# Narrower count windows and a second PSUM bank for the sums in a graph network's tensor pass

## The chip, the cores and the metric

One core of a Trainium2 chip runs the whole kernel in one launch. The metric is device time in microseconds (us), the median of several runs. Engines: PE is TensorE's matmuls, PEld its weight loads, DVE is VectorE, ACT is ScalarE, POOL is GpSimd, SP is SyncE, which only issues DMAs here.

## The reference

Four graph layers over 6250 nodes and 100000 edges (`src`, `dst`, sorted by `dst`), each with a residual and a layer norm. What the change touches is in the first layer, and a matrix that layer builds on the side for the later ones:

```python
x0s, x1s = y0[edge_src], y1[edge_src]                       # rows gathered by source
edge_features = concatenate([mid0a, mid0b, mid1a, mid1b])   # products with edge weights
agg = segment_sum(edge_features, edge_dst, num_segments=N)  # layer 0, the tensor pass
...
msg = z[src]; agg = segment_sum(msg, dst, ...)              # layers 1 and 3
```

Since `dst` is sorted and dense at low nodes (node number grows with the square of the edge's place), a segment sum over the first edges can also be done as a product with a matrix of counts: how many edges go from source s to node d.

## The kernel before

Edges are cut into tiles of 128 and groups of 4 tiles; there are 196 groups. The **tensor pass** (`tensor_pass`, line 1123) takes one group per turn. GpSimd issues four indirect gathers (line 1189), one per tile, into a ring of 4 groups (it waits on `summed` for the group that is 4 back, line 1186). TensorE makes edge weights (lines 1239 and 1249), ScalarE applies SiLU and a scale (lines 1206 and 1214), VectorE multiplies rows and weights into two operands, `prod_a` and `prod_b` (line 1051 and its neighbours), and makes a one-hot of the node within the group (line 1303). TensorE then sums over the edges with 8 + 8 float32 matmuls (line 1272) into the PSUM bank `sums`; VectorE adds the two results to the aggregates (`add_up`, line 1289). VectorE's order in a turn is: operands of group q, then `add_up` of group q-1. TensorE waits for that `add_up` (line 1268) before it writes `sums` for group q, because there is one bank.

Beside it a **count matrix** `dense` is built in the same turns (`LateBuild`, line 2603; share 0 of it, tiles 0 to 467, in turns 0 to 189, so two or three tiles a turn: `turns`, line 2643). Tiles are joined into windows of consecutive tiles. `windows_of` (line 65) picks them by a cost, so that no window needs room for over 30 nodes (`narrow`, line 111); `room_for` gives the width. For each tile VectorE makes a one-hot of (node within the window, block of the source), 49 x width columns (line 2664), and for four tiles at once one of the source within its block (line 2658). TensorE multiplies them into PSUM, at most 512 columns a matmul (line 2685). `counts` holds three banks. At a window's last tile TensorE also adds the last column that the window before left in the stage (line 2680, offset read from SBUF by `position`, line 2636). Then ScalarE evicts the window into a stage of 256 nodes (`evict`, line 2700, activation in line 2718). TensorE may begin the next window when the one before it is evicted (line 2672), ScalarE may evict when its last tile is counted (line 2706). ScalarE takes a turn's evictions after the turn's SiLU and scale. Within a turn TensorE does the tiles up to the first that ends a window ahead of the sums, the others behind them (`cut`, line 1263). A full stage is stored to DRAM by SP (line 2733, 3136 KB); there are 13 such runs of windows in the pass, and two stages.

After the pass, SP loads the node features (`features`, line 1178) once the last stores have landed; the next phase starts with them. The count matrix is read back by the gate pass (line 1418) and by the four sage passes (line 1772) in rows of 768 or 1152 nodes.

Which windows the code makes is worked out from lines 54 to 73 alone. Before: 138 windows in share 0, of 2 to 13 tiles, at most 1470 columns.

Of the kernel before, what the change touches and what calls it, by code (L numbers as in the profile page):

```python
# [28 lines left out]
P = 128  # L29
# [81 lines left out]
NEAR_ENDS, NEAR_WIDTHS = windows_of(0, HOT_TILES, 30)  # L111
# [34 lines left out]
assert SPLIT * SPLIT_COLS * P == BASIS * EDGE_COLS and STACK <= P and BUILD_KEYS <= 3 * 512  # L146
assert 0 <= PAIRED and PAIRED + COLD_GROUPS <= HOT_GROUPS and BLOCKS < COLD_GROUPS
assert min(b - a for a, b in zip(HOT_CUTS, HOT_CUTS[1:])) > 1
# [4 lines left out]
def dense_width(share):  # L153

    return ALLOWED[share] + sum(WIDTHS[w] - 1 for w in SHARES[share][4]) + STAGE_COLS

# [966 lines left out]
def tensor_pass(nc, gathers, name, table, width, idx, rel, iota, bases, aggs, extra):  # L1123

    A = 2
    with Scope(nc, name) as s:
        rows = s.sb("rows", [P, RING, GROUP_TILES, width])
        hot = s.sb("hot", [P, 2, GROUP_TILES, WIN])
        sums = s.ps("sums", [P, 512])
# [102 lines left out]
        def _(pe):  # L1232
# [24 lines left out]
            def body(i):  # L1257
                for h in range(RING):
                    q, r = i * RING + h, h % 2
                    weights(q + 1, (h + 1) % 2)  # L1260
                    hidden_layer(q + LOOK)
                    turn = build.turns(q, BUILD_TURNS)
                    cut = next((n + 1 for n, t in enumerate(turn) if build.ended(t)), len(turn))
                    for t in turn[:cut]:
                        build.products(pe, t)

                    if holds_back(q * n_acc):
                        pe.wait_ge(added, q * n_acc)
                    pe.wait_ge(operands_made, q + 1)
                    for a, prod in enumerate((prod_a, prod_b)):  # L1270
                        for t in range(GROUP_TILES):
                            ins = nc.tensor.matmul(sums[:, a * WIN:(a + 1) * WIN], prod[:, r, t, :], hot[:, r, t, :],  # L1272
                                                   start=(t == 0), stop=(t == GROUP_TILES - 1))
                    ins.then_inc(summed, 1)
                    for t in turn[cut:]:
                        build.products(pe, t)
# [4 lines left out]
        def _(dve):  # L1281
            def add_up(q, start):
# [4 lines left out]
                for a, region in enumerate(aggs):  # L1287
                    into = cols(region, start, REACHES[q])
                    nc.vector.tensor_tensor(into, into, sums[:, a * WIN:a * WIN + REACHES[q]], ALU.add).then_inc(added, 1)  # L1289
# [715 lines left out]
class Far:  # L2005
# [5 lines left out]
    def __init__(self, nc, sb):  # L2011
        self.any, self.group = sb("far_any", [1, 1], I32), sb("far_group", [1, WINDOWS], I32)
# [7 lines left out]
def prep_phase(nc, rel, bases, offsets, key, low, hot_rel, src_idx, wide_iota, far, inputs, ident, loads, pieces, pieces_loaded,  # L2020
               last_loads, rooms):

    with Scope(nc, "prep") as s:
# [47 lines left out]
        def _(dve):  # L2071
# [56 lines left out]
            for _, _, node, _, _, runs in SHARES:  # L2128
                for a, _ in runs[1:]:
                    at = HOT_CUTS[a]  # L2130
                    nc.vector.tensor_scalar(offsets[:, at + 1:at + 2], based[0:1, at:at + 1], float(-node), None, ALU.add)
# [29 lines left out]
            nc.vector.tensor_scalar(far.group[:], count_ps[0:1, 0:WINDOWS], -1.0, 0.0, ALU.add, ALU.max)  # L2161
# [6 lines left out]
            nc.vector.tensor_scalar(far.any[:], top[:], -0.5, None, ALU.is_ge)  # L2168
# [434 lines left out]
class LateBuild:  # L2603


    def __init__(self, nc, s, share, part, key, low, offsets, same, iota, dense, stages, stored, room=None):


        self.key_from, _, _, _, self.windows, self.runs = SHARES[share]
# [57 lines left out]
    def products(self, pe, t):  # L2667
# [8 lines left out]
        if ends and w > self.windows[0]:  # L2676
# [5 lines left out]
                                  start=False, stop=False, skip_group_check=True)  # L2682
        for at in range(0, keys, 512):
            wide = min(512, keys - at)
            ins = self.nc.tensor.matmul(self.counts[:, at:at + wide], self.hot_low[:, (t // G) % 2, t % G, :],  # L2685
                                        self.hot_key[r][:, at:at + wide], start=begins, stop=ends)
# [39 lines left out]
    def store(self, sp, q):  # L2726
# [5 lines left out]
        at = self.position(SP_E, HOT_CUTS[first] + 1, self.most) if q > 0 else 0  # L2732
# [181 lines left out]
def gnn_kernel(nc, inp, out):  # L2914
# [3 lines left out]
    with sbuf:  # L2918
# [10 lines left out]
        offsets = sb("offsets", [1, DENSE_TILES], I32)  # L2929
        iota, ident = sb("iota", [P, WIN]), sb("ident", [P, P])  # L2930
        ones, eps = sb("ones", [P, P]), sb("eps", [P, 1])
        inv_cols = sb("inv_cols", [P, BLOCKS])
        slot_idx = sb("slot_idx", [P, BLOCKS * SLOTS], I32)
        scale, shift = sb("scale", [P, 2]), sb("shift", [P, 2])
# [6 lines left out]
        with Scope(nc, "const") as s:  # L2941
# [3 lines left out]
            def _(dve):  # L2945
                nc.vector.memset(ones[:], 1.0)
                nc.vector.memset(X[:, NP:REGION], 0.0)
                nc.vector.memset(eps[:], EPS)
# [380 lines left out]
```

## Time and profile before

| | us |
|---|---|
| median of 3 runs | 4152.91 (4146.51 to 4159.01) |
| the profiled execution | 4154.11 |
| its span | 4152.2 |
| of the span: PE busy | 3219.9 (78%) |
| DVE busy | 2353.6 (57%) |
| ACT busy | 1233.5 (30%) |
| POOL busy | 2723.6 (66%) |
| tensor pass: first gather starts, last one starts | 115.2, 1166.4 |

Busy times of engines overlap, and a share over the whole span mixes phases with different limits. The mean granted TensorE clock is 0.866 of full speed. Line numbers in the profile are those of the kernel before. A row of a timeline has its start, its duration, engine, line, operation, output and inputs, and in brackets how long the engine was idle before it and which engine's work ended that.

### The profile page before, as it was taken

Reading aid. Unit: us, or ns where it says so; the run is one execution under the profiler, and the core shown is the slowest. Engines: PE = TensorE matmul, PEld = TensorE weight load, DVE = VectorE, ACT = ScalarE, POOL = GpSimd, SP = SyncE. Lnnn points to the kernel's source line nnn. Section 1 sums busy time; section 2 is a strip of 40 time slices with the busy share of each in tenths; the row PEclk is TensorE's granted clock in tenths of the full one; section 3 lists DMA queues with packets and bytes.
Section 4 is the critical chain, followed back from the end, with each engine's and each line's share of the span. In section 5 each row is a group of like instructions: output and inputs, shape, how many; then the busy total and the mean of one; then the engine's idle time right before and its main releaser. Section 6 shows DMA issues by size and latency. Waiting matters only on the chain. (4 is left out here: it accounts for less than half of the span.)

```text
span 4152.2 us, 70522 instructions
## 1 busy us (share of the span) xinstructions
PE 3219.9 (78%) x23509; PEld 2310.3 (56%) x23621; DVE 2353.6 (57%) x7895; ACT 1233.5 (30%) x2805; POOL 2723.6 (66%) x2731
## 2 busy tenths in 40 slices
PE   2688788788878888755544457996999889997997
PEld 2577676666646565533322244664666666775554
DVE  5688788888845677566667672236233333334223
ACT  1333344444524455344322340003111131112112
POOL 1777777777624777457747756653777667775774
PEclk8799999999989999875555568998999999998998
DMA  5432445666754555313344548982999769996996
GB/s 180 111 82 70 99 100 105 118 122 127 124 145 125 128 140 135 81 41 81 81 93 82 111 90 279 282 256 99 307 301 301 245 234 298 309 300 214 294 291 187
DMA packets 522641, 702.45 MB, mean 169 GB/s; under 512 B 70731, under 2 KB 415858, under 8 KB 521382
## 3 DMA queue, kind: packets, MB, share of 16 engines
q1 hardware_dynamic: 414630, 435.93, 38.5%
q0 software_dynamic: 107648, 261.94, 22.6%
q8 instruction: 196, 3.21, 0.3%
q14 instruction: 167, 1.37, 0.1%
HBM read 579.08 MB, written 118.51 MB: 168 GB/s over the span
## 5 line engine op out<-in xcount | busy, mean ns | idle before, releaser
L1786 POOL DMA_INDIRECT pass_rows<-table_sage,src_idx x1040 | 998.0, 960 | 367.7 <-issue 294.0
L1189 POOL DMA_INDIRECT pass_rows<-table_tensor,src_idx x784 | 775.4, 989 | 279.4 <-issue 231.9
L1845 PE MATMUL pass_dense_ps<-x 128*128 128x512 f16 x3528 | 604.7, 328 | 28.4 <-DMA x<-table_sage 26.9
L2770 POOL DMA_INDIRECT sort_rows<-table_sort,slot_idx x392 | 399.6, 1019 | 171.2 <-issue 116.4
L1845 PE MATMUL pass_dense_ps<-rb 128*128 128x512 f16 x2646 | 466.4, 331 | 31.3 <-DMA rb<-table_sage 27.2
L1845 PEld LDWEIGHTS pass_dense_ps<-x 128*128 128x128 bf16 x3528 | 336.0, 98 | 242.0 <-DMA x<-table_sage 28.7
L1432 POOL DMA_INDIRECT pass_rows<-table_gate,src_idx x314 | 332.5, 1059 | 159.8 <-issue 91.5
L1272 PE MATMUL pass_sums_ps<-pass_hot,pass_prod_a 128*128 128x128 f32 x1568 | 240.2, 301 | 167.0 <-DVE rb L1289 165.7
L1845 PEld LDWEIGHTS pass_dense_ps<-rb 128*128 128x128 bf16 x2646 | 229.2, 98 | 236.5 <-DMA rb<-table_sage 33.0
L1916 DVE TENSOR_TENSOR pass_scaled_sums<-pass_sums_ps,rc 128x52 f32<-128x52 f32 (+16 forms) x316 | 57.2, 222 | 517.8 <-PE pass_sums_ps L1879 480.1
L1272 PEld LDWEIGHTS pass_sums_ps<-pass_hot,pass_prod_a 128*128 128x128 f32 x1568 | 211.2, 208 | 213.2 <-DVE rb L1289 199.7
L1206 ACT ACTIVATE pass_hidden<-pass_hidden_ps 100x512 f32<-100x512 f32 x198 | 118.1, 597 | 581.6 <-PE pass_hidden_ps L1239 580.5
L1526 PE MATMUL pass_dense_ps<-pass_weighted,rd 128*128 128x512 f32 (+1 forms) x588 | 234.9, 547 | 70.8 <-DVE pass_weighted L1617 70.7
L1916 DVE TENSOR_TENSOR rb<-pass_sums_ps,rc 128x66 f32<-128x66 f32 (+10 forms) x104 | 24.1, 232 | 404.1 <-PE pass_sums_ps L1879 393.0
L2685 PE MATMUL sort_counts_ps<-sort_hot_key,sort_hot_low 128*128 128x512 bf16 (+4 forms) x323 | 139.3, 567 | 120.8 <-DVE sort_hot_key L2664 88.9
L1272 PE MATMUL pass_sums_ps<-pass_hot,rd 128*128 128x128 f32 x1568 | 230.0, 295 | 0.0
L1249 PE MATMUL pass_weight_ps<-fc,pass_hidden 100*128 100x128 f32 x1576 | 218.9, 284 | 0.0
L1879 PE MATMUL pass_sums_ps<-pass_hot,pass_rows 128*128 128x62 bf16 (+15 forms) x5040 | 199.3, 193 | 24.7 <-issue 14.0
L1272 PEld LDWEIGHTS pass_sums_ps<-pass_hot,rd 128*128 128x128 f32 x1568 | 213.9, 212 | 0.0
L1879 PEld LDWEIGHTS pass_sums_ps<-pass_hot,pass_rows 128*128 128x128 bf16 x5040 | 189.8, 97 | 39.2 <-issue 30.5
L1249 PEld LDWEIGHTS pass_weight_ps<-fc,pass_hidden 100*128 100x128 f32 x1576 | 204.2, 201 | 11.1 <-issue 2.3
L1526 PEld LDWEIGHTS pass_dense_ps<-pass_weighted,rd 128*128 128x128 f32 x588 | 117.2, 210 | 166.3 <-issue 86.5
(391 smaller groups left out, 6403.0 us busy)
## 6 DMA issues: line engine op xcount, KB each, us to landing
rb<-dense SPq DMA_DIRECT2D x196, 288.0 KB
x<-dense SPq DMA_DIRECT2D x294, 192.0 KB
x<-table_sage SPq DMA_DIRECT2D x294, 192.0 KB
dense<-re SPq DMA_DIRECT2D x10, 3136.0 KB, 24.2
rb<-dense SPq DMA_DIRECT2D x98, 309.5 KB
pass_counts<-dense SPq DMA_DIRECT2D x147, 192.0 KB
rb<-table_sage SPq DMA_DIRECT2D x294, 96.0 KB
dense<-x SPq DMA_DIRECT2D x6, 3136.0 KB, 26.3
```

The lines of the kernel that those rows point to most:

```text
L1189: nc.gpsimd.indirect_dma_start(rows[:, h, t, :], None, table, bass.IndirectOffsetOnAxis(ap=idx[:, at:at + 1], axis=0)).then_inc(gathered[h ...
L1206: nc.scalar.activation(hidden[:, q % 2, :], hidden_ps[0:HID, :], ACT.Silu, scale=1.0 / math.sqrt(BASIS)).then_inc(hidden_made, 1)
L1249: ins = nc.tensor.matmul(weight_ps[:, r, t * P:(t + 1) * P], hidden[:, r, t * P:(t + 1) * P], extra["w_fc2"], start=True, stop=True)
L1272: ins = nc.tensor.matmul(sums[:, a * WIN:(a + 1) * WIN], prod[:, r, t, :], hot[:, r, t, :], start=(t == 0), stop=(t == GROUP_TILES - 1))
L1432: nc.gpsimd.indirect_dma_start(rows[:, h, t, :], None, table, bass.IndirectOffsetOnAxis(ap=idx[:, at:at + 1], axis=0)).then_inc(gathered[h ...
L1526: ins = nc.tensor.matmul(dense_ps[:, at:to], messages[:, k, 0:P], weighted[:, n % 2, at:to], start=(b == 0), stop=(b == BLOCKS - 1))
L1786: nc.gpsimd.indirect_dma_start(rows[:, h, t, :], None, table, bass.IndirectOffsetOnAxis(ap=idx[:, at:at + 1], axis=0)).then_inc(gathered[h ...
L1845: ins = nc.tensor.matmul(dense_ps[:, a * bank_cols + at:a * bank_cols + to], table_ring[:, k, from_table:from_table + P], counts_ring[:, k ...
L1879: ins = nc.tensor.matmul(sums[:, r, a * P:a * P + reach], rows[:, h, t, at:at + P], hot[:, r, t, 0:reach], start=(t == 0 and part == 0), s ...
L1916: ins = nc.vector.tensor_tensor(scaled_sums[:, a, 0:reach], sums[:, r, a * P:a * P + reach], cols(inv_count, start, reach), ALU.mult)
L2685: ins = self.nc.tensor.matmul(self.counts[:, at:at + wide], self.hot_low[:, (t // G) % 2, t % G, :], self.hot_key[r][:, at:at + wide], sta ...
L2770: nc.gpsimd.indirect_dma_start(rows[:, b, j, :], None, table, bass.IndirectOffsetOnAxis(ap=slot_idx[:, at:at + 1], axis=0)).then_inc(gathe ...
```

## The change

Share 0's windows are limited to room for 20 nodes. That gives 217 windows, 107 of them of one tile (tiles 361 to 467, widths 12 to 16); the widest needs 980 columns. `counts` shrinks to two banks (its size comes from the widest window) and `sums` gets two, used by turns: TensorE waits for `add_up` of group q-2 where it waited for group q-1. In a window of one tile the carried column opens the accumulation, and the first 49 columns get a matmul of their own. The position of a run in DRAM gets a place of its own in `offsets`, since with one tile per window the neighbouring entry is taken. Some small SBUF tensors are joined. There are still 13 runs. Share 1, built in the sort phases, keeps its windows. A hunk that only renames `eps` is left out.

```diff
--- before.py
+++ after.py
@@ -108,7 +108,7 @@
 COLD_GROUPS = GROUPS - HOT_GROUPS
 NEAR_NODES, LATE_FROM, LATE_TO = 2304, 2204, 3442
 LATE_COLS = LATE_TO - LATE_FROM
-NEAR_ENDS, NEAR_WIDTHS = windows_of(0, HOT_TILES, 30)
+NEAR_ENDS, NEAR_WIDTHS = windows_of(0, HOT_TILES, 20)
 LATE_ENDS, LATE_WIDTHS = windows_of(HOT_TILES, DENSE_TILES, 34)
 HOT_CUTS, WIDTHS = [0] + NEAR_ENDS + LATE_ENDS, NEAR_WIDTHS + LATE_WIDTHS
 GATE_WINDOWS, DENSE_WINDOWS = len(NEAR_WIDTHS), len(WIDTHS)
@@ -143,9 +143,8 @@
 BUILD_KEYS, KEYS = BLOCKS * max(NEAR_WIDTHS), BLOCKS * max(WIDTHS)
 PAIRED = HOT_GROUPS - GROUPS // 2
 UNPAIRED = [*range(PAIRED), *range(PAIRED + COLD_GROUPS, HOT_GROUPS)]
-assert SPLIT * SPLIT_COLS * P == BASIS * EDGE_COLS and STACK <= P and BUILD_KEYS <= 3 * 512
+assert SPLIT * SPLIT_COLS * P == BASIS * EDGE_COLS and STACK <= P and BUILD_KEYS <= 2 * 512
 assert 0 <= PAIRED and PAIRED + COLD_GROUPS <= HOT_GROUPS and BLOCKS < COLD_GROUPS
-assert min(b - a for a, b in zip(HOT_CUTS, HOT_CUTS[1:])) > 1
 assert MOST_TILES * P <= 2048 and KEYS <= 4 * 512
 assert ITERS == BLOCKS and TILES * P >= N_EDGES and REGION >= N_NODES + WIN and CHUNK * CHUNKS == NP
 
@@ -153,6 +152,11 @@
 def dense_width(share):
 
     return ALLOWED[share] + sum(WIDTHS[w] - 1 for w in SHARES[share][4]) + STAGE_COLS
+
+
+def run_offset(share, run):
+
+    return DENSE_TILES + share * len(SHARES[0][5]) + run
 
 
 def window_limits():
@@ -1126,7 +1130,7 @@
     with Scope(nc, name) as s:
         rows = s.sb("rows", [P, RING, GROUP_TILES, width])
         hot = s.sb("hot", [P, 2, GROUP_TILES, WIN])
-        sums = s.ps("sums", [P, 512])
+        sums = s.ps("sums", [P, 2, 512])
         beside = s.ps("beside", [P, 512])
         y_ea1 = beside[:, 0:2 * GROUP_TILES * MUL].rearrange("p (t c u) -> p t c u", c=2, u=MUL)
         ea_at = 2 * GROUP_TILES * MUL
@@ -1264,12 +1268,12 @@
                     for t in turn[:cut]:
                         build.products(pe, t)
 
-                    if holds_back(q * n_acc):
-                        pe.wait_ge(added, q * n_acc)
+                    if holds_back((q - 1) * n_acc):
+                        pe.wait_ge(added, (q - 1) * n_acc)
                     pe.wait_ge(operands_made, q + 1)
                     for a, prod in enumerate((prod_a, prod_b)):
                         for t in range(GROUP_TILES):
-                            ins = nc.tensor.matmul(sums[:, a * WIN:(a + 1) * WIN], prod[:, r, t, :], hot[:, r, t, :],
+                            ins = nc.tensor.matmul(sums[:, r, a * WIN:(a + 1) * WIN], prod[:, r, t, :], hot[:, r, t, :],
                                                    start=(t == 0), stop=(t == GROUP_TILES - 1))
                     ins.then_inc(summed, 1)
                     for t in turn[cut:]:
@@ -1286,7 +1290,7 @@
                     dve.wait_ge(added, q * n_acc)
                 for a, region in enumerate(aggs):
                     into = cols(region, start, REACHES[q])
-                    nc.vector.tensor_tensor(into, into, sums[:, a * WIN:a * WIN + REACHES[q]], ALU.add).then_inc(added, 1)
+                    nc.vector.tensor_tensor(into, into, sums[:, q % 2, a * WIN:a * WIN + REACHES[q]], ALU.add).then_inc(added, 1)
 
             def keep_beside(q):
                 return nc.vector.tensor_copy(ea_beside[:, q % 2, :], cols(extra["edge_attr"], q * GROUP_TILES * 4, GROUP_TILES * 4))
@@ -2009,7 +2013,8 @@
 
 
     def __init__(self, nc, sb):
-        self.any, self.group = sb("far_any", [1, 1], I32), sb("far_group", [1, WINDOWS], I32)
+        found = sb("far_found", [1, 1 + WINDOWS], I32)
+        self.any, self.group = found[:, 0:1], found[:, 1:1 + WINDOWS]
         self.shift = sb("far_shift", [P, WINDOWS])
         self.gathered = [nc.alloc_semaphore(f"far_gathered{k}", at) for k, at in enumerate((250, 228))]
         self.missed = sb("far_missed", [P, DENSE_TILES], BF16)
@@ -2125,10 +2130,11 @@
                         nc.vector.tensor_scalar(offsets[:, at + 1:to], based[0:1, at + 1:to], based[0:1, at:at + 1], None,
                                                 ALU.subtract)
             after(nc.vector.tensor_tensor(place, dst[:, 0:DENSE_TILES], based, ALU.subtract))
-            for _, _, node, _, _, runs in SHARES:
-                for a, _ in runs[1:]:
-                    at = HOT_CUTS[a]
-                    nc.vector.tensor_scalar(offsets[:, at + 1:at + 2], based[0:1, at:at + 1], float(-node), None, ALU.add)
+            for share, (_, _, node, _, _, runs) in enumerate(SHARES):
+                for q, (a, _) in enumerate(runs):
+                    at, to = HOT_CUTS[a], run_offset(share, q)
+                    if q > 0:
+                        nc.vector.tensor_scalar(offsets[:, to:to + 1], based[0:1, at:at + 1], float(-node), None, ALU.add)
             nc.vector.tensor_copy(low, low_part)
             nc.vector.tensor_copy(block_f, block_part)
             nc.vector.tensor_scalar(under, place, -1.0, -1.0, ALU.mult, ALU.add)
@@ -2158,14 +2164,14 @@
             assert done == prep_steps
             dve.wait_ge(counted, 1)
 
-            nc.vector.tensor_scalar(far.group[:], count_ps[0:1, 0:WINDOWS], -1.0, 0.0, ALU.add, ALU.max)
+            nc.vector.tensor_scalar(far.group, count_ps[0:1, 0:WINDOWS], -1.0, 0.0, ALU.add, ALU.max)
             after(nc.vector.tensor_copy(last[:], base_ps[:, 0:WINDOWS]))
             nc.vector.tensor_scalar(none[:], last[:], 0.0, -float(after_all_nodes()), ALU.is_equal, ALU.mult)
             after(nc.vector.scalar_tensor_tensor(off[:], last[:], -1.0, starts[:], ALU.add, ALU.subtract))
             nc.vector.tensor_tensor(far.shift[:], off[:], none[:], ALU.add)
             dve.wait_ge(turned, 1)
             after(nc.vector.reduce_max(top[:], most_ps[:, 0:P], mybir.AxisListType.X))
-            nc.vector.tensor_scalar(far.any[:], top[:], -0.5, None, ALU.is_ge)
+            nc.vector.tensor_scalar(far.any, top[:], -0.5, None, ALU.is_ge)
 
         @block.tensor
         def _(pe):
@@ -2606,6 +2612,7 @@
     def __init__(self, nc, s, share, part, key, low, offsets, same, iota, dense, stages, stored, room=None):
 
 
+        self.share = share
         self.key_from, _, _, _, self.windows, self.runs = SHARES[share]
         self.part, self.first, self.end = part, self.runs[part[0]][0], self.runs[part[1] - 1][1]
         self.stored, self.offsets, self.same = stored, offsets, same
@@ -2679,11 +2686,12 @@
             offset = self.position(PE_E, HOT_CUTS[w], self.columns(self.run_of(w - 1)) - 1)
             self.nc.tensor.matmul(self.counts[:, 0:BLOCKS], self.same,
                                   stage[:, :, bass.ds(offset, 1)].rearrange("p b d -> p (b d)"),
-                                  start=False, stop=False, skip_group_check=True)
-        for at in range(0, keys, 512):
-            wide = min(512, keys - at)
-            ins = self.nc.tensor.matmul(self.counts[:, at:at + wide], self.hot_low[:, (t // G) % 2, t % G, :],
-                                        self.hot_key[r][:, at:at + wide], start=begins, stop=ends)
+                                  start=begins, stop=False, skip_group_check=not begins)
+        alone = begins and ends and w > self.windows[0]
+        cuts = [0] + [BLOCKS] * alone + [*range(512, keys, 512), keys]
+        for at, to in zip(cuts, cuts[1:]):
+            ins = self.nc.tensor.matmul(self.counts[:, at:to], self.hot_low[:, (t // G) % 2, t % G, :],
+                                        self.hot_key[r][:, at:to], start=begins and not (alone and at == 0), stop=ends)
         ins.then_inc(self.counted, 1)
 
     def stage_turn(self, q, count):
@@ -2729,7 +2737,7 @@
         sp.wait_ge(self.evicted, end - self.first)
         if q > 0:
             sp.wait_ge(self.stored[(q - 1) % n], 16 * ((q - 1) // n + 1))
-        at = self.position(SP_E, HOT_CUTS[first] + 1, self.most) if q > 0 else 0
+        at = self.position(SP_E, run_offset(self.share, q), self.most) if q > 0 else 0
         sp.dma_start(self.dense[:, :, bass.ds(at, self.columns(q))].rearrange("b p d -> p b d"),
                      self.staged(q)).then_inc(self.stored[q % n], 16)
 
@@ -2926,12 +2934,12 @@
         rel = sb("rel", [P, TILES + GROUP_TILES])
         src_idx = sb("src_idx", [P, TILES], I32)
         bases = sb("bases", [1, GROUPS + 2], I32)
-        offsets = sb("offsets", [1, DENSE_TILES], I32)
+        offsets = sb("offsets", [1, DENSE_TILES + sum(len(share[5]) for share in SHARES)], I32)
         iota, ident = sb("iota", [P, WIN]), sb("ident", [P, P])
-        ones, eps = sb("ones", [P, P]), sb("eps", [P, 1])
+        ones, small = sb("ones", [P, P]), sb("small", [P, 5])
+        eps, scale, shift = small[:, 0:1], small[:, 1:3], small[:, 3:5]
         inv_cols = sb("inv_cols", [P, BLOCKS])
         slot_idx = sb("slot_idx", [P, BLOCKS * SLOTS], I32)
-        scale, shift = sb("scale", [P, 2]), sb("shift", [P, 2])
         stats = sb("stats", [P, BLOCKS * 6])
         chunk_halves = [stats[:, m * CHUNKS * 6:(m + 1) * CHUNKS * 6] for m in range(2)]
 
```

## Rows read from the trace of the kernel before

**Rows 1.** The page, its first line.
```profile
span 4152.2 us, 70522 instructions
```

**Rows 2.** The gathers of line 1189: the page's part 5.
```profile
L1189 POOL DMA_INDIRECT pass_rows<-table_tensor,src_idx x784 | 775.4, 989 | 279.4 <-issue 231.9
```

**Rows 3.** The same line by itself: min/median/max ns, then who it waited for.
```profile
L1189 POOL DMA_INDIRECT pass_rows<-table_tensor,src_idx x784: 938/944/2128, 115.2 to 1166.4; - x196
...
  PE pass_sums_ps L1272: 44.9, 23
```

**Rows 4.** Stretches of the tensor pass, gathers alone: us, POOL busy (count), clock, DMA.
```profile
132.00:542.00 410.00, 305.55 (x315) 0.92 0.37 85
542.00:914.00 372.00, 276.24 (x276) 0.93 0.55 110
914.00:1156.00 242.00, 172.13 (x173) 0.92 0.73 132
```

**Rows 5.** Waits in the tensor pass: us in total, times, longest us.
```profile
DVE pass_dot L1051 <- DMA pass_rows<-table_tensor,src_idx: 177.7, 72, 11.3
PE pass_sums_ps L1272 <- DVE rb L1289: 165.7, 72, 11.1
```

**Rows 6.** Timeline (start us, us, engine, line): a store of dense, a late gather.
```profile
192.93 0.40 SPq L2733 DMA_DIRECT2D dense<-re  x1
...
214.01 0.94 POOL L1189 DMA_INDIRECT pass_rows<-table_tensor,src_idx  x1 [3.28 <-PE pass_sums_ps L1272]
```

**Rows 7.** Timeline: a gather's descriptors beside the one-hots of line 2664.
```profile
939.67 1.35 POOL L1189 DMA_INDIRECT pass_rows<-table_tensor,src_idx  x1 [0.30 <-issue]
...
940.11 1.27 DVE L2664 TENSOR_SCALAR more_hot_keys<-rc,rd 128x1470 bf16<-128x1470 f16 x2
```

**Rows 8.** One-hots of line 2664 by width: count, busy us, mean ns.
```profile
L2664 DVE TENSOR_SCALAR rc<-rc,rd 128x1274 bf16<-128x1274 f16 x38 | 21.4, 587 | 0.0
...
L2664 DVE TENSOR_SCALAR rc<-rc,rd 128x686 bf16<-128x686 f16 x24 | 9.4, 415 | 0.0
```

**Rows 9.** Timeline of TensorE in one turn with three tiles of width 30.
```profile
943.58 1.05 PE L1249 MATMUL pass_weight_ps<-fc,pass_hidden 100*128 100x128 f32 x8
...
945.32 0.24 PE L2680 MATMUL pass_counts_ps<-re,rd 128*128 x1
...
946.02 1.05 PE L1272 MATMUL pass_sums_ps<-pass_hot,pass_prod_a 128*128 128x128 f32 x8
...
948.08 0.80 PE L2685 MATMUL pass_counts_ps<-more_hot_keys,rc 128*128 128x512 bf16 x3
...
948.71 1.05 PE L1249 MATMUL pass_weight_ps<-fc,pass_hidden 100*128 100x128 f32 x8
```

**Rows 10.** Timeline: evictions of a window, and TensorE before and after one.
```profile
461.13 0.75 ACT L2718 ACTIVATE re<-pass_counts_ps 128x686 f32 x1
...
1141.50 0.10 PEld L2680 LDWEIGHTS pass_counts_ps<-re,rd 128*128 128x128 bf16 x1 [0.23 <-issue]
...
1141.57 0.72 PE L2685 MATMUL pass_counts_ps<-more_hot_keys,rc 128*128 128x512 bf16 x3
...
1142.72 1.26 ACT L2718 ACTIVATE re<-pass_counts_ps 128x1274 f32 x1 [1.84 <-PE pass_counts_ps L2685]
...
1144.03 0.33 PEld L2685 LDWEIGHTS pass_counts_ps<-more_hot_keys,rc 128*128 128x128 bf16 x3 [0.99 <-ACT re L2718]
```

**Rows 11.** Timeline: eight matmuls of line 1272 after a short and a long idle.
```profile
404.02 1.16 PE L1272 MATMUL pass_sums_ps<-pass_hot,pass_prod_a 128*128 128x128 f32 x8 [0.96 <-DVE rb L1289]
...
804.58 2.08 PE L1272 MATMUL pass_sums_ps<-pass_hot,pass_prod_a 128*128 128x128 f32 x8 [4.88 <-DVE rb L1289]
```

**Rows 12.** Timeline: the last store of dense, and the phase after the pass.
```profile
1151.77 0.41 SPq L2733 DMA_DIRECT2D dense<-re  x1
...
1195.88 1.83 PE L2421 MATMUL tpost_acc_ps<-x,wsc 128*128 128x448 f32 x2 [10.40 <-PEq L238]
```

**Rows 13.** The page's part 5: the products that read dense again.
```profile
L1845 PE MATMUL pass_dense_ps<-x 128*128 128x512 f16 x3528 | 604.7, 328 | 28.4 <-DMA x<-table_sage 26.9
```

More of the change, by code:

```diff
@@ L2947, in _ @@
                 nc.vector.memset(X[:, NP:REGION], 0.0)
-                nc.vector.memset(eps[:], EPS)
+                nc.vector.memset(eps, EPS)
                 nc.vector.memset(rel[:, TILES:], -1.0)
```

## The prediction

> **What bounds the kernel now.** The change works inside the tensor pass (some 1050 of the span's 4152.2 us [rows 1, 3]), so I read that pass. First the group of its gathers on the page: 784 of them, 775.4 us busy and 279.4 us idle before them, nearly all "issue" [rows 2]. Busy and idle together are 1054.8 us, the pass itself: GpSimd paces it. The median gather takes 944 ns [rows 3] and the usual gap is 0.30 us [rows 7], so four of them need 4 x 1.244 = 5.0 us a group, and 784 need 975 us. That is a floor this change doesn't touch. Above it lie about 80 us: gathers that last longer (989 mean against 944 median, 784 x 0.045 = 35 us) and waits for the sums (44.9 us in 23 [rows 3], of which 23 x 0.3 is ordinary gap: 38 us).
>
> Then the stretches: 315 gathers in 410 us, 276 in 372, 173 in 242, or 1.30, 1.35 and 1.40 us each [rows 4]. The last stretch is turns 147 to 189, where the change makes windows of one tile.
>
> Then the waits. "PE waited 165.7 us for L1289" [rows 5] looks like what the second bank removes. It isn't: in VectorE's order `add_up` follows the operands of the group that TensorE wants, and these wait for gathers (177.7 us [rows 5]). The row names only what came last. The two additions take some 0.25 us behind the operands; that much TensorE can gain a turn, and where GpSimd sets the pace nothing follows from it.
>
> The waits that do cost come 20 us behind a store of `dense`: a store is issued at 192.93, landings fall late, by up to 11.3 us [rows 5], the ring of four groups hides most of that, and GpSimd loses 3.28 - 0.30 = 3 us at 214.01 [rows 6]. There are 13 stores before and after.
>
> **The change part by part.** The sum is made against the profiled execution's 4154.1 us, 1.2 above the median of 4152.9.
>
> *Narrower one-hots.* By lines 54 to 73 the columns of share 0 fall from 458,738 to 354,662. Tiles 0 to 193 stay as they are, tiles 194 to 360 fall by 22%, tiles 361 to 467 by 45% (135,338 to 74,284, a mean of 1265 to 694). VectorE gains 587 - 415 = 172 ns a tile there [rows 8], 0.42 us a turn of 2.46 tiles; it has slack at GpSimd's pace, so directly nothing. Indirectly: a gather lasted 1.35 us beside such one-hots, not 0.94 [rows 7], and 35 us went that way in all. In the middle stretch the excess is 276.24 - 276 x 0.944 = 15.7 us [rows 4]; one-hots fall by about a fifth: -3 us. In the last stretch, by the same working 8.8 us, I count it below. The Trainium skill ("SBUF — State Buffer", "Who interferes with whom") says that whichever of the two engines comes second is fully blocked for the other's whole instruction; by that rule the saving would follow the one-hots' time or more, some -5 in place of -3, and the one row above has the gather 0.41 us longer beside 1.27 us of one-hots, less than full blocking.
>
> *Second bank for sums.* Where GpSimd waits for sums behind a store, the sums now start 0.25 us earlier; about 8 such places ahead of the last stretch: -2 us. A lighter VectorE and TensorE catch up sooner: -1 us, the small waits of under 2 us among the 23.
>
> *One-tile windows (turns 147 to 189).* One turn of TensorE with three wide tiles lasts 948.71 - 943.58 = 5.13 us [rows 9]. In it a tile of 1470 columns takes 0.63 (948.08 to 948.71), a tile with a carry 0.70 (945.32 to 946.02), so the carry 0.07; the sums take 2.06 (946.02 to 948.08), the weights and the hidden layer 945.32 - 943.58 - 0.63 = 1.11. After: 694 columns are 0.30, the carry comes with every tile, and the 49 columns apart are priced like it: 0.44 a tile. Three tiles 3.17 + 1.32 = 4.5 us, two tiles 4.05: 0.5 us less work than before. Against it stands a new chain. The next tile is the next window and must wait for ScalarE: from the end of a product (1142.29) to the eviction 0.43, the eviction of 686 columns 0.75, from its end to TensorE 0.05, and 0.23 for reading the offset when TensorE's queue has run dry [rows 10]: 1.46 us. The first tile of a turn has 1.11 us of weights as cover and waits 0.4. The second is behind the sums (2.06) and waits for nothing to speak of. The third has no cover: 1.5. Of the 43 turns 20 have three tiles: 6.4 us; 23 have two: 4.45. Mean 5.35, over GpSimd's 5.0. TensorE becomes the bound here: 43 x 5.35 = 230, plus one late landing of 11 us [rows 5] until GpSimd is a ring ahead; after that the stores are hidden. 241 against 242 now [rows 4]: -1 us. Queued behind the waiting third tile are the weights of the group after next, then ScalarE's scale and VectorE's product; these have a turn of slack.
>
> *79 more evictions and offsets.* ScalarE: half busy, nothing beside the chain above. In the middle stretch 21 more windows, one end a turn mostly, behind the sums: nothing; without that cover 1.5 us each in the 11 turns that have three tiles and two ends, 16 us, the range's upper part.
>
> *Tail.* The last store is issued at 1151.77 and the next phase starts at 1195.88 [rows 12], 44 us after, the same for both. *Preparation:* the same instructions, a smaller iota load, nothing. *Row pitch of dense:* 3154 to 3447 nodes of 2 bytes, neither a round number. Its readers wait 26.9 us for DMA beside 604.7 us of products [rows 13]: between -5 and +20 us; I take 0, the pieces being as long as before.
>
> Sum: -3 - 2 - 1 - 1 = -7; with 1.2 off for the median, **4145 us**.
>
> **The rivals.**
> *A: the evictions hide and both engines catch up.* If a tile's eviction is over when TensorE wants it, the last stretch runs at 5.0 x 43 = 215 plus 5 stores x 3 plus 5 for long gathers = 235, -7 in place of -1, and the middle's waits halve, -4 more: 4135. For it: TensorE and VectorE each have 0.4 to 0.5 us less a turn. Against it: 1.46 us of chain with no cover.
> *B: the second bank gives back what the wait row shows.* It can give no more than GpSimd's floor: 1054 - 975 = 79 us, 4075. Against it: 165.7 is VectorE waiting for rows.
> *C (slower): the third tile's wait brings the clock down.* With 0.96 us idle eight matmuls took 1.16 us, with 4.88 us idle 2.08 [rows 11], which is the 1.2 GHz level after 2.4. If idle times of 1.5 us are enough, each three-tile turn pays for its sums twice, 1.7 us more: 20 x 1.7 = 34, and 4180. It decides from where between 0.96 and 4.88 us the clock falls. The Trainium skill ("TensorE: Matmul & The Clock Gate", "A second HAM failure mode: psum-queue depth-cycling") tells of a kernel whose short idles between groups of matmuls made the clock swing; by it this case would come true, by the first of the two rows not.
> *D: the new pitch of dense slows its readers:* +15, 4160.
> *E: nothing changes,* GpSimd alone sets the pace: 4153.
>
> **How the numbers follow.** Under 0.3% (12.5 us) a measurement of this kernel can't tell from no change, so the line is 4140.5 and 4165.5. The forecast has 0.46 (4133 to 4158), A 0.22, B 0.04, C 0.17, D 0.05, E 0.06. Faster: A, B and 0.06 of the forecast's low end, 0.32. Slower: C, 0.02 of D, 0.03 for chains longer than priced, 0.22. Same: 0.46. The range leaves out B and the outer ends of A and C: 4126 to 4180.
>
> **What would show it.** Right: gathers still 944 ns at the median; waits of TensorE for ScalarE's evictions in turns 147 to 189, near 1.5 us, some 20 of them; GpSimd's waits for sums there many and short, not five long ones; gathers' mean nearer 980. Wrong: this stretch at 235 us or less (A), eight matmuls of 2 us after short idles (C), a pass shorter by over 20 us (B), or a difference behind the pass (D).

## The result and the profile after

| | before | after |
|---|---|---|
| median of the runs side by side, us | 4154.02 (4 runs) | 4184.55 (4 runs, 4182.56 to 4199.4) |
| ratio, 95% interval | | 1.0084 [1.006, 1.0107] |
| the profiled execution, us | 4154.11 | 4199.4 |
| its span, us | 4152.2 | 4196.8 |
| tensor pass, first of `tpost` starts at | 1195.88 [rows 12] | 1229.61 |

The change makes the kernel slower by 0.6 to 1.1%. The forecast was 4145 and its range ended at 4180: both are wrong. The profiled execution is itself 15 us above the other three runs after the change; of the 44.6 us between the spans 33.7 are there when the tensor pass hands over, and these are what is explained here. The other 11 lie in later phases, which do the same work in both: they took 2956.3 us before and 2967.2 after, and between 2947.6 and 2969.4 in the profiled executions of the experiments below, so this is within what executions differ by.

The page's part 5 has the gathers and the products of the sums, after the change (busy us, mean ns, idle before them and who ended it):

```profile
L1193 POOL DMA_INDIRECT pass_rows<-table_tensor,src_idx x784 | 765.7, 977 | 318.6 <-issue 229.4
...
L1276 PE MATMUL pass_sums_ps<-pass_hot,pass_prod_a 128*128 128x128 f32 x1568 | 239.5, 301 | 169.9 <-DVE ra L1293 143.9
```

Against [rows 2] the gathers are 9.7 us shorter in all, as the narrower one-hots were to make them, and wait 39.2 us longer. "issue" (229.4 against 231.9) is unchanged, so the added idle time is waiting for sums (44.9 us before [rows 3], 86.4 after). TensorE's wait for VectorE's additions is still there with two banks.

The stretches of the pass, after (us, POOL busy and count, clock, DMA share, GB/s), to set beside [rows 4]:

```profile
133.00:545.00 412.00, 311.98 (x323) 0.95 0.36 84
545.00:913.00 368.00, 267.36 (x271) 0.91 0.56 112
913.00:1188.00 275.00, 166.04 (x172) 0.88 0.62 116
```

The first is 2 us longer, the second 4 us shorter, and the third, turns 147 to 189 with their one-tile windows, goes from 242 to 275 us. **The whole loss is in those 43 turns.** In them the gathers are not the limit any longer: 166 us busy of 275.

The waits of that stretch, after (us in total, times, longest):

```profile
PEld pass_counts_ps L2687 <- issue: 91.7, 71, 6.5
POOL pass_rows L1193 <- PE pass_sums_ps L1276: 65.8, 22, 9.3
DVE re L1055 <- ACT pass_weight_ps L1218: 52.9, 32, 6.6
ACT re L2726 <- PE pass_counts_ps L2693: 50.6, 31, 3.3
ACT x L2726 <- PE pass_counts_ps L2693: 47.6, 30, 3.2
```

and the same view before, from 914 to 1156:

```profile
POOL pass_rows L1189 <- PE pass_sums_ps L1272: 20.3, 10, 4.3
...
ACT x L2718 <- PE pass_counts_ps L2685: 15.0, 6, 8.4
...
ACT re L2718 <- PE pass_counts_ps L2685: 11.3, 9, 1.8
```

GpSimd's wait for sums goes from 20.3 to 65.8 us. The two rows of line 2726 show ScalarE waiting 98 us for products of counts (26 before), while line 2687, the product that takes over the last column of the window before (the carry), shows TensorE waiting 91.7 us in 71 places. Each waits for the other: a ring of two engines, not a busy one. "issue" on line 2687 is mostly the same wait, seen by the weight load after the offset has been read.

A timeline of TensorE and ScalarE shows one turn of each kind and then what the clock does (start, duration, idle before in brackets):

```profile
1027.80 1.09 PE L1253 MATMUL pass_weight_ps<-fc,pass_hidden 100*128 100x128 f32 x8
...
1029.63 0.25 PE L2687 MATMUL pass_counts_ps<-x,rd 128*128 x1 [0.52 <-ACT x L2726]
...
1031.84 0.24 PE L2687 MATMUL pass_counts_ps<-x,rd 128*128 x1
...
1031.90 0.48 PE L2693 MATMUL pass_counts_ps<-rc 128*128 128x49 bf16 x3
1032.81 0.75 ACT L2726 ACTIVATE x<-pass_counts_ps 128x686 f32 x1 [1.46 <-PE pass_counts_ps L2693]
1034.03 0.10 PEld L2687 LDWEIGHTS pass_counts_ps<-x,rd 128*128 128x128 bf16 x1 [1.98 <-issue]
1034.04 0.24 PE L2687 MATMUL pass_counts_ps<-x,rd 128*128 x1 [1.66 <-ACT x L2726]
...
1034.42 1.09 PE L1253 MATMUL pass_weight_ps<-fc,pass_hidden 100*128 100x128 f32 x8
...
1036.24 0.24 PE L2687 MATMUL pass_counts_ps<-x,rd 128*128 x1 [0.52 <-ACT x L2726]
...
1036.63 1.09 PE L1276 MATMUL pass_sums_ps<-pass_hot,pass_prod_a 128*128 128x128 f32 x8
...
1038.92 1.09 PE L1253 MATMUL pass_weight_ps<-fc,pass_hidden 100*128 100x128 f32 x8
...
1045.24 0.25 PE L2687 MATMUL pass_counts_ps<-x,rd 128*128 x1 [1.66 <-ACT x L2726]
...
1045.62 1.09 PE L1253 MATMUL pass_weight_ps<-fc,pass_hidden 100*128 100x128 f32 x8
...
1047.57 1.98 PE L1276 MATMUL pass_sums_ps<-pass_hot,pass_prod_a 128*128 128x128 f32 x8
```

The carries start at 1029.63, 1031.84, 1034.04 and 1036.24: one tile every 2.20 us, whether weights, sums or nothing lie between. From one carry to the next is one link of a serial chain. The products end at 1032.38, the eviction starts 0.43 later and takes 0.75, the next carry's weights load 0.47 after its end (1033.56 to 1034.03), and carry and products take 0.55. A turn with three tiles is three links (1027.80 to 1034.42: 6.62 us), a turn with two is two (4.50). In the third link nothing covers TensorE's 1.66 us. In the link with the sums, from 1029.63 to 1031.84, TensorE is never idle: its own work (carry, products, sums) takes the same 2.20 us, so there the chain and the work are equally long.

After a second such idle time, at 1045.24, the next eight matmuls of the sums take 1.98 us, not 1.09: the 1.2 GHz level. Over the 43 turns the granted clock is 0.88, before 0.92; each microsecond at 1.2 GHz counts as one with 0.5, so 2 x (1 - clock) summed over slices of 1 us gives 68 us at the low level, before 37. By the trace's record of the granted clock it falls 15 times in these turns, each time right behind, or in, an idle time of TensorE of 1.57 us or more; before, it falls five times, behind idle times of 3.95 to 7.30 us, and there is no idle time between 1 and 3.9 us. Not every such idle time brings a fall: behind those that begin at 1032.4 (1.66 us), 1070.3 (1.67) and 1113.7 (1.84) the clock stays.

The turns of TensorE, from weights to weights, in turns 147 to 188 (worked out from the weight loads of lines 1249 and 1253):

| | before | after |
|---|---|---|
| 23 turns with two tiles, median, mean | 4.61, 5.60 | 5.66, 5.92 |
| 19 turns with three tiles, median, mean | 5.13, 5.79 | 6.88, 7.08 |
| us at the low clock, turns 147 to 189 | 37 | 68 |

The Trainium skill ("TensorE: Matmul & The Clock Gate", "A second HAM failure mode: psum-queue depth-cycling") describes a kernel in which short idle times between groups of matmuls came often enough to make the clock swing. This trace agrees: the third links' idle times of 1.57 to 1.96 us did.

The store of a full stage shows in the chain too. One is issued at 997.80, and behind it:

```profile
998.59 0.48 PE L2693 MATMUL pass_counts_ps<-more_hot_keys,rc 128*128 128x49 bf16 x3
1000.09 0.74 ACT L2726 ACTIVATE x<-pass_counts_ps 128x686 f32 x1 [2.14 <-issue]
1001.95 0.10 PEld L2687 LDWEIGHTS pass_counts_ps<-x,rd 128*128 128x128 bf16 x1 [3.22 <-issue]
```

ScalarE starts 1.02 us behind the product's end, not 0.43, and the carry's load 1.12 us behind the eviction's end, not 0.47: this link lasts 3.44 us. The first whole link behind each of the first four of the five stores of this stretch is like it (1.02 to 1.06 and 1.08 to 1.12), and the second nearly; at the fifth the emptying of a stage, below, hides it. Both hand-overs read an offset from SBUF; that this read is what the store slows was not tried.

### The profile page after: what moved, and what is told of

Its sections match the earlier page's. It is cut to its first block and busy times, and to the rows that moved or that the text cites. A ratio compares the mean times of both kernels' runs of the same rounds, so it can differ in the third digit from the quotient of the medians.

```text
span 4196.8 us, 70978 instructions
## 1 busy us (share of the span) xinstructions
PE 3218.5 (77%) x23556; PEld 2302.3 (55%) x23557; DVE 2331.5 (56%) x7895; ACT 1266.7 (30%) x2884; POOL 2708.3 (65%) x2731
## 5 line engine op out<-in xcount | busy, mean ns | idle before, releaser
L1193 POOL DMA_INDIRECT pass_rows<-table_tensor,src_idx x784 | 765.7, 977 | 318.6 <-issue 229.4
L1276 PE MATMUL pass_sums_ps<-pass_hot,pass_prod_a 128*128 128x128 f32 x1568 | 239.5, 301 | 169.9 <-DVE ra L1293 143.9
L2693 PE MATMUL sort_counts_ps<-sort_hot_key,sort_hot_low 128*128 128x512 bf16 x340 | 145.8, 569 | 121.1 <-DVE sort_hot_key L2671 92.2
```

The costliest lines, as they stand in the source:

```text
L1193: nc.gpsimd.indirect_dma_start(rows[:, h, t, :], None, table, bass.IndirectOffsetOnAxis(ap=idx[:, at:at + 1], axis=0)).then_inc(gathered[h ...
L1276: ins = nc.tensor.matmul(sums[:, r, a * WIN:(a + 1) * WIN], prod[:, r, t, :], hot[:, r, t, :], start=(t == 0), stop=(t == GROUP_TILES - 1))
L2693: ins = self.nc.tensor.matmul(self.counts[:, at:to], self.hot_low[:, (t // G) % 2, t % G, :], self.hot_key[r][:, at:to], start=begins and ...
```

## The experiments

Below, "147 to 189" is the time from turn 147's to turn 190's addition in the profiled execution: 241.3 us before, 274.3 after. The theory after the result: the chain of evictions paces the late turns, its uncovered link brings the clock down, and the second bank does nothing. Rivals: the narrower windows cost elsewhere, the second bank costs, or only the clock does it.

**e1_one_bank: the change with one bank for sums.**

```diff
-        sums = s.ps("sums", [P, 2, 512])
+        sums = s.ps("sums", [P, 512])
-                    if holds_back((q - 1) * n_acc):
-                        pe.wait_ge(added, (q - 1) * n_acc)
+                    if holds_back(q * n_acc):
+                        pe.wait_ge(added, q * n_acc)
```

> The changed kernel with one PSUM bank for the tensor pass's sums, as before the change; the narrow windows stay. Theory P (the one-tile windows make TensorE and ScalarE take turns, and the second bank gives nothing): within 5 us of the changed kernel, some 30 us above the kernel before; turns 147 to 189 last 270 to 280 us. Theory B2 (the second bank itself costs, by letting TensorE and VectorE meet in a bad order): back at the kernel before, within 8 us. Theory B3 (the second bank gives something that the one-tile windows hide): 10 us or more above the changed kernel.

Measured: 4177.64 us, ratio 1.0072 [1.0049, 1.0094]; 147 to 189: 272.5. The interval overlaps with the change's: the second bank neither gives nor costs anything that can be told. With it, TensorE's matmuls wait 131.2 us for the addition in this pass, without it 148.1; those 17 us of waiting don't come back as time (turns 0 to 189 take 1054.3 us with it, 1048.3 without). VectorE waits for gathers about as long in both (151.6 and 153.8 us), which fits additions that come behind late operands; this is read from the rows, not tried.

**e2_wide_late and e3_narrow_late: which tiles lose.** Both have one bank for sums. e2 has windows of at most 20 nodes up to tile 360 and of 30 behind it; e3 the other way round.

```diff
-NEAR_ENDS, NEAR_WIDTHS = windows_of(0, HOT_TILES, 20)
+SPLIT_AT = 361
+FIRST_ENDS, FIRST_WIDTHS = windows_of(0, SPLIT_AT, 20)
+LAST_ENDS, LAST_WIDTHS = windows_of(SPLIT_AT, HOT_TILES, 30)
+NEAR_ENDS, NEAR_WIDTHS = FIRST_ENDS + LAST_ENDS, FIRST_WIDTHS + LAST_WIDTHS
```

> Windows of at most 20 nodes for tiles 0 to 360, and the windows of before (at most 30 nodes, two or three tiles) for tiles 361 to 467; three count banks and one bank for the sums again. Theory P: the loss is gone; the kernel before within 6 us, or up to 6 us faster, since the narrower one-hots of tiles 194 to 360 spare VectorE and GpSimd a little. Rival D (the wider row pitch of the count matrix or the many more windows slow the later phases): a good part of the 30 us stays.

> The other half: windows as before for tiles 0 to 360, one-tile windows of at most 20 nodes for tiles 361 to 467; one bank for the sums. Theory P: the whole loss is here, 25 to 38 us above the kernel before, and turns 147 to 189 last 270 to 280 us. Rival D: little of it is here.

Measured: e2 4137.91 us, 0.998 [0.997, 0.9989], 147 to 189 in 241.1; e3 4170.84 us, 1.0062 [1.0045, 1.0079], 270.5. The loss goes with the one-tile windows behind tile 360 and with nothing else. e2 is just faster than the kernel before, but that the narrower windows ahead of tile 361 are the reason is not shown. Its turns 79 to 146 take 362.9 us where they took 372.5, but in e3, where these turns have the windows of before, they take 365.6; and e2's turns 0 to 78 are 5.6 us shorter as well, with next to nothing changed in them.

**e4_between: the second tile's products between the two halves of the sums,** in turns with three tiles, so that some work covers the third.

```diff
+                    between = turn[cut:cut + 1] if len(turn) - cut > 1 else []
...
+                        if a == 0:
+                            for t in between:
+                                build.products(pe, t)
```

> The changed kernel, but in a turn with three tiles the second tile's products stand between the two halves of the sums, the third's behind them. Nothing else changes. Theory P: the third tile's wait for the eviction gets 1.0 us of the sums as cover, the second tile's wait rises a little; of about 2 us a three-tile turn some 0.7 to 1 us are won, 15 to 25 us in all with the idle times too short for the clock to fall so often: 10 to 20 us above the kernel before. If late landings behind the stores, not the evictions, make the loss: no change against the changed kernel.

Measured: 4160.75 us, 1.0038 [1.0027, 1.0049]; 147 to 189: 264.5. The turns with three tiles kept their median of 6.88: three links take 6.6 us or more in either order. The turns with two fell from 5.66 to 4.76 and the time at the low clock from 68 to 41 us. So the order of work within a turn buys back clock, not chain.

**e5_fill: keep TensorE busy in the uncovered link.** Ten matmuls whose result nobody reads are added ahead of each third tile behind tile 360.

```diff
-                    for t in turn[cut:]:
+                    for n, t in enumerate(turn[cut:]):
+                        if n > 0 and build.start + t >= 361:
+                            pe.wait_ge(added, q * n_acc)
+                            for _ in range(10):
+                                nc.tensor.matmul(sums[:, 1 - r, 2 * WIN:4 * WIN], build.same, build.iota[:, 0:2 * WIN],
```

> The changed kernel with ten idle-time matmuls (bf16, 256 columns, into the unused half of the other sums bank, about 1.1 us at the full clock) ahead of the third tile's wait, in the turns of the one-tile windows. They compute nothing that is used. In the changed kernel's trace TensorE spends about 68 us of turns 147 to 189 at 1.2 GHz, against 37 before. Theory K (a good part of the loss is the clock, which falls after the third tile's idle time and doubles the sums of the turn behind it): 8 to 18 us faster than the changed kernel, turns with two tiles back from a median of 5.7 to under 4.9 us, turns with three tiles as long as they were (6.9) or a little longer. Theory L (only the chain of evictions counts): no change or up to 5 us slower.

Measured: 4174.15 us, 1.0043 [1.0025, 1.0061]; 147 to 189: 259.4. Its timeline:

```profile
1043.25 1.25 PE L1283 MATMUL pass_sums_ps<-rc,rd 128*128 128x256 f16 x10
1043.85 0.75 ACT L2731 ACTIVATE re<-pass_counts_ps 128x686 f32 x1 [2.12 <-PE pass_counts_ps L2698]
...
1045.10 0.25 PE L2692 MATMUL pass_counts_ps<-re,rd 128*128 x1 [0.59 <-ACT re L2731]
```

The idle time falls from 1.66 to 0.59 us, the link stays as long (6.90 a turn with three tiles), and the low clock falls from 68 to 24 us, the turns with two tiles from 5.66 to 4.59. By this the clock is worth some 15 of the stretch's 33 us (274.3 - 259.4 = 14.9); that the chain itself is the other 18 is a difference and was not measured alone. The split is rough: the filling took away 44 us at the low clock where the change had added 31, and the edit also makes TensorE wait for the additions ahead of the third tile.

**e6_short_evict: shorten the link.** The evictions of one-tile windows copy 98 columns in place of 588 to 784, so most counts behind tile 360 are left out.

```diff
+        wide = 2 if self.key_from == 0 and w > 110 else wide
```

> The changed kernel, but an eviction of a one-tile window copies 98 columns in place of 588 to 784, so that most of share 0's counts behind tile 361 are left out; the products, waits and offsets stay. An eviction falls from about 0.75 to 0.25 us. Theory P: every wait for an eviction is 0.5 us shorter, the third tile's and the first's, so three-tile turns fall from 6.9 to about 6.0 us, two-tile turns from 5.7 to about 5.0; 20 to 30 us faster than the changed kernel, near the kernel before. If the rest of the chain (semaphores, reading the offset) or the clock is what counts: 5 to 10 us.

Measured: 4144.87 us, 0.9969 [0.9957, 0.9982]; 147 to 189: 233.4, a larger gain than was expected. An eviction takes 0.39 us where it took 0.75:

```profile
1028.37 0.39 ACT L2727 ACTIVATE re<-pass_counts_ps 128x98 f32 x1 [1.52 <-PE pass_counts_ps L2693]
...
1037.67 1.98 PE L1276 MATMUL pass_sums_ps<-pass_hot,pass_prod_a 128*128 128x128 f32 x8
```

The mean eviction of the stretch falls from 0.81 to 0.38 us. The links with the weights fall from a median of 2.30 to 1.85 us and those with nothing between from 2.33 to 1.87, while those with the sums stay at 2.20 or a little over, where TensorE's own work fills them. So turns with three tiles fall from 6.88 to 5.94 (0.94, near 2 x 0.45), those with two to 4.21, and 41 us come back, more than the loss. Part of these is clock: it is low for 24 us and not 68. Of 17 idle times of 1.16 to 1.53 us none has a fall right behind it; the four falls come behind 1.79, 2.17, 2.35 and 5.53 us (the second row is behind the first of these). This is the cause shown by itself: nothing but the evictions' length was changed, and chain and clock followed.

**e7_two_a_turn: at most two links in a turn.** The tiles from 361 on are spread two to a turn over turns 136 to 189, the earlier ones go 2.65 a turn instead of 2.46.

```diff
+        late = (HOT_TILES - TWO_FROM + 1) // 2
+        return t * (count - late) // TWO_FROM if t < TWO_FROM else count - late + (t - TWO_FROM) // 2
```

> The changed kernel with another spread of the tiles over the same 190 turns: the one-tile windows (tiles 361 to 467) two a turn in turns 136 to 189, the tiles before them 2.65 a turn in turns 0 to 135. No third tile waits any more. Theory P: two-tile turns at about 4.5 us are shorter than GpSimd's 5.0, the last stretch is paced by the gathers and the late landings again, and the loss is gone: 4125 to 4145 us, at or below the version with wide late windows (4138). Against it: if the one-tile windows cost in any turn, two of them in more turns keep most of the 30 us.

**e8_wide_two_a_turn: the control,** the same spread with the windows of before and one bank for sums.

> A control for it: the windows of the kernel before (at most 30 nodes, three count banks, one sums bank) with the same new spread of tiles. By theory P the spread alone takes little: the last stretch has two wide tiles a turn in place of 2.46, VectorE and TensorE get 0.5 us a turn to catch up behind a store, the turns ahead of it lose that. Within 6 us of the kernel before; if it is over 8 us faster, the spread and not the narrow windows makes what e7 wins.

Measured: e7 4128.21 us, 0.9933 [0.9917, 0.995]; e8 4149.42 us, 0.999 [0.9979, 1.0001]. **e7 beats both kernels**, and the spread alone doesn't. Two links take 4.4 us at best and the median turn from 136 on 4.76, less than four gathers (5.0), so the chain hides. The gathers' group in e7, as lines give it with every releaser:

```profile
L1194 POOL DMA_INDIRECT pass_rows<-table_tensor,src_idx x784 | 768.8, 981 | 262.3 <-issue 233.8 <-PE pass_sums_ps L1277 25.9 <-POOLq L243 2.6
```

It waits 25.9 us for sums, before 44.9 [rows 3], after 86.4. In the profiled executions turns 0 to 189 take 999 us (407.7 + 309.4 + 282.0), against 1023 before and 1015 for e8.

**e9_two_a_turn_one_bank: e7 with one bank for sums,** the same edit as in e1.

> The kernel with two one-tile windows a turn, its sums taken back to one PSUM bank. Theory (GpSimd and the operands set the pace, and the third tile's chain is gone): the second bank is worth nothing here either, ratio to the kernel before 0.992 to 0.9945, as with two banks (0.9933). Rival (with the third tile gone TensorE is close to the pace, so that the 0.25 us of the two additions per turn now shows): 54 late turns x 0.25 us = 13 us slower than with two banks, ratio 0.9965.

Measured: 4148.44 us against 4166.94 for the kernel before on that chip, 0.9954 [0.9936, 0.9971]. The interval overlaps e7's, and the ratio lies between the two expectations, so this doesn't settle whether the second bank is worth something once the chain is out of the way. The late stretch took 289.6 us against 282.0, but the median turn there is not longer (4.67 against 4.76); what differs is the number of turns above 9 us, six against four, and VectorE's waits for gathers in the stretch, 33.5 us in 6 places against 25.8 in 5: a difference of 7.7, as large as the 7.6. That would make it late landings and not the bank. But TensorE's waits for the additions differ by as much (20.4 us in 5 against 12.4 in 5), and no run separates the two, so the cause stays open. That e7's version beats the kernel before holds with either.

| run | ratio | 147 to 189, us | two tiles | three tiles | low clock, us |
|---|---|---|---|---|---|
| before | 1 | 241.3 | 4.61 | 5.13 | 37 |
| after | 1.0084 | 274.3 | 5.66 | 6.88 | 68 |
| e1 one bank | 1.0072 | 272.5 | 5.52 | 6.90 | 65 |
| e2 wide late | 0.998 | 241.1 | 4.73 | 5.13 | 31 |
| e3 narrow late | 1.0062 | 270.5 | 5.64 | 6.95 | 65 |
| e4 between | 1.0038 | 264.5 | 4.76 | 6.88 | 41 |
| e5 fill | 1.0043 | 259.4 | 4.59 | 6.90 | 24 |
| e6 short evictions | 0.9969 | 233.4 | 4.21 | 5.94 | 24 |

(medians of turns 147 to 188.)

## Why the prediction was wrong

**The step that failed** is the term "one-tile windows (turns 147 to 189)": -1 us forecast (242 to 241), +33 us measured (241.3 to 274.3). The chain was seen, its place was right (ScalarE's eviction ahead of the third tile) and so was TensorE becoming the bound; the sizes were off and one consequence was left to a rival.

- *The link.* It was priced at 1.46 us of waiting and 0.44 of work, 1.90. Measured 0.43 + 0.75 + 0.47 + 0.55 = 2.20. The 0.47 from the eviction's end to the carry's load was 0.05 + 0.23 in the sum, from rows of another place; the products took 0.55 with the carry, priced 0.44 by their columns.
- *The turn with three tiles.* Waits were put at 0.4, 0 and 1.5; they were 0.52, 0 and 1.66, a turn of 6.62 in place of 6.4, and a median of 6.88. By the means, 19 x (7.08 - 6.4) = 13 us. The better working would have been: three tiles are three links, two are two, for as long as the work between is no longer than a link.
- *The turn with two tiles.* Forecast 4.45, the best ones 4.41 to 4.50, but the median 5.66 and the mean 5.92: 23 x 1.47 = 34 us, the larger part. Half of it is rival C: the third tile's wait brings the clock down. C named +1.7 us for each three-tile turn's sums, +34 us and 4180. In fact the low clock falls mostly on the turn behind, often one with two tiles, and e5 puts it at some 15 us: there the 19 two-tile turns that don't follow a store fall from a mean of 5.33 to 4.57. C had the mechanism, but only half of its size was there; that its 4180 is near the 4184.55 measured is luck. The other half, 17 us, is in four turns right behind a store (154, 162, 178 and 184: 7.69, 7.65, 7.52 and 12.13 us), which the filling leaves at 6.67, 7.28, 7.75 and 11.37.
- *The late landing.* VectorE waits 28.8 us for gathers in this stretch before; after, no such row is among the view's costliest, down to 5.6 us: with TensorE the bound, late landings hide. The 11 us set aside for one were not used. But "after that the stores are hidden" is wrong: a store lengthens the next link by 1.2 us and the one behind it by about 1, as behind the one at 997.80. Against the forecast's 241, 13 + 34 - 11 = +36, near the 33 measured.
- *Two slips in the working.* Turns 147 to 189 hold 19 turns with three tiles and 24 with two, not 20 and 23, which makes the forecast 228 in place of 230; and the cut of tiles 155 to 193 changes too, though hardly their columns. Neither matters beside the rest.
- *The emptying of a stage.* ScalarE's 5.43 us for it stood in no term. With TensorE already the bound, it delays the sums of its own turn (rows of after; it is part of the turns' means above):

```profile
1141.10 5.43 ACT L2718 ACTIVATE re<-rc 128x6272 f32<-128x6272 f16 x1 [1.17 <-PE pass_counts_ps L2693]
...
1148.25 0.25 PE L2687 MATMUL pass_counts_ps<-re,rd 128*128 x1 [6.14 <-ACT re L2726]
...
1152.84 0.94 POOL L1193 DMA_INDIRECT pass_rows<-table_tensor,src_idx  x1 [9.32 <-PE pass_sums_ps L1276]
```

GpSimd's gap there is 9.32 us. Before, the same emptying of 5.43 us (at 1119.25) held TensorE for 3.95 us and GpSimd for 3.94. Yet TensorE's turns 184 and 185 took 16.5 us together before and 19.4 after, and of these 3 us some 2.8 are what a two-tile and a three-tile turn lose anywhere by the medians. So the emptying is missing from the forecast, but little of the 33 us is in it. This is read from the two traces, no run varied it.

**What held.** *Narrower one-hots:* the mean gather fell from 989 to 977 ns. The -3 us in the middle can't be told: turns 79 to 146 went from 372.5 to 368.4 us, in e2 to 362.9, but to 365.6 in e3 too, which has the old windows there. *Second bank,* -2: nothing that can be told (e1). That the wait row of the addition would not go with the second bank held: 165.7 us before, 143.9 after. *Evictions in the middle,* nothing, up to 16 us in the range: nothing (368.4 against 372.5 us). *Tail and row pitch:* from the last store to the next phase 1185.30 to 1229.61 is 44.3 us, before 44.1; no loss behind the pass could be told. Rivals A, B, D and E fell (D by what executions differ by, no run varied the pitch alone): the last stretch took 275 us and not 235, the second bank gave nothing, and the loss was in the pass.

What would have told beforehand: three links of even 1.90 us are 5.7, above the 5.0 us of four gathers, for 19 turns of 43; and an idle time of 1.46 us lay between rows 11's two cases, so C's chance of 0.17 was low for what the rows left open.

## What to carry to other kernels

When a tile's result goes from one engine to another and back before the next tile may start, price that as a link and count links per turn: here 2.20 us, of which 0.9 was handing over, and no other work in the turn shortens it. Work between two links costs nothing as long as it is shorter than the link, and sets the pace where it is longer. Making windows smaller multiplies the links; spread them so that the most in any one turn stay under the pace of the engine that bounds the loop (e7), rather than keeping an even mean of 2.46 with nearly every second turn at three. An idle time that an added wait leaves on TensorE is paid twice if the clock follows it, and the payment falls on the next turn.

## What the runs showed of the hardware

- Behind idle times of 1.57 to 1.96 us of TensorE between groups of matmuls the granted clock often fell to 1.2 GHz, and eight matmuls then took 1.98 us instead of 1.09; behind some idle times of the same length it stayed (1.66 us, ended at 1034.04). In e5 it also fell behind a lone one, 1.75 us at 942.5. In e6 none of 17 idle times of 1.16 to 1.53 us was followed by a fall. Filling 1.25 us of the third link's idle time brought the time at the low clock from 68 to 24 us.
- From the end of ScalarE's eviction to TensorE's load of its last column, at an offset read into a register, 0.47 us passed; from TensorE's last product to ScalarE's start 0.43. In the first link behind a store of 3136 KB they were 1.08 to 1.12 and 1.02 to 1.06.
- ScalarE's eviction of 98 columns took 0.39 us, of 686 columns 0.75: a seventh of the columns took half of the time.
